# GpSimd's embedding gather sent between the second and the third step of a derivative

**Profile.** How to read it: one execution, slowest core, us unless ns; L and a number is a source line. 1 busy time by engine, 2 the same in 40 slices (tenths; PEclk the granted TensorE clock), 3 DMA queues, 4 the chain that set the end, 5 groups by cost and what they waited for, 6 DMA issues and landing times. The chain is left out here.

```text
span 693.5 us, 11707 instructions
## 1 busy us (share of the span) xinstructions
PE 576.2 (83%) x3061; PEld 387.1 (56%) x3061; DVE 466.7 (67%) x1334; ACT 288.9 (42%) x694; POOL 389.9 (56%) x478
## 2 busy tenths in 40 slices
PE   5688888888888999999999865157885888887897
PEld 3366666566666776534566654134553555555775
DVE  5478888887888775354688874324774777774676
ACT  1233333333333442233656432033663666665554
POOL 4466766666675644010026656777774773773671
PEclk9799999999999999999999775576998999998999
DMA  5100000000004995030001341299999999997996
GB/s 187 30 17 16 18 21 17 16 17 17 15 24 201 419 427 235 1 122 0 1 1 45 129 190 61 70 357 392 322 337 345 326 349 308 335 342 250 294 326 204
DMA packets 69191, 117.63 MB, mean 170 GB/s; under 512 B 7952, under 2 KB 58896, under 8 KB 66320
## 3 DMA queue, kind: packets, MB, share of 16 engines
q1 hardware_dynamic: 38112, 68.21, 27.0%
q0 software_dynamic: 10752, 29.37, 12.8%
q10 hardware_dynamic: 20272, 19.41, 8.1%
HBM read 54.05 MB, written 54.53 MB: 157 GB/s over the span
## 5 line engine op out<-in xcount | busy, mean ns | idle before, releaser
L506 POOL DMA_INDIRECT sorted_z<-big,sloti x96 | 95.0, 990 | 38.5 <-issue 32.1
L1029 DVE COPY w_d<-tab 128x387 f32 x144 | 72.9, 549 | 38.3 <-PE ps L1292 21.0
L1074 PE MATMUL ps<-ident,tab 128*128 128x128 f32 x384 | 59.7, 291 | 42.3 <-DVE tab L805 21.2
L1074 PEld LDWEIGHTS ps<-ident,tab 128*128 128x128 f32 x384 | 45.6, 148 | 64.1 <-DVE tab L805 31.3
L539 POOL DMA_INDIRECT big<-sorted_o,sloti x64 | 60.6, 947 | 36.5 <-issue 18.9
L673 ACT ACTIVATE w_v<-ps,w_d 64x128 f32<-64x128 f32 x144 | 52.2, 363 | 61.0 <-PE ps L1303 57.6
L1074 PE MATMUL ps<-ident,weights 128*128 128x128 f32 x288 | 50.7, 303 | 31.2 <-DMA weights<-sorted_z 31.2
L1292 PE MATMUL ps<-w_d,w_v 64*128 64x256 f32 x288 | 53.2, 448 | 18.5 <-ACT w_v L673 18.5
L441 POOL TENSOR_TENSOR tab<-tab 128x256 f32<-128x256 f32 x32 | 23.2, 726 | 79.5 <-DVE tab L802 79.5
L1105 PE MATMUL ps<-tab 128*128 128x256 f32 x256 | 65.5, 379 | 0.0
L1068 PE MATMUL ps<-weights,big 128*128 128x512 f32 x128 | 62.0, 608 | 0.5 <-ACT big L577 0.5
(11 more groups left out here) (179 smaller groups left out, 1213.0 us busy)
## 6 DMA issues: line engine op xcount, KB each, us to landing
sorted_z<-tab SPq DMA_DIRECT2D x12, 1536.0 KB, 22.2
weights<-sorted_z SPq DMA_DIRECT2D x72, 256.0 KB
sorted_o<-weights ACTq DMA_DIRECT2D x72, 256.0 KB, 4.9
tab<-big SPq DMA_DIRECT2D x32, 256.0 KB
big<-ffn_b SPq DMA_DIRECT2D x1, 4096.0 KB, 13.1
out<-tab SPq DMA_DIRECT2D x32, 128.0 KB
tab<-ffn_w SPq DMA_DIRECT2D x1, 3096.0 KB, 10.3
tab<-ffn_w2a SPq DMA_DIRECT2D x3, 1032.0 KB, 6.3
```

The lines of the kernel that those rows point to most:

```text
L506: pool.indirect_dma_start(out=sorted_z[r], out_offset=bass.IndirectOffsetOnAxis(ap=sloti[:, t, r:r + 1], axis=0), in_=z2_all[:, t, :], in_ ...
L1029: dve.tensor_copy(w_d[:, 2 * (s % WS) + h, :].rearrange("p (s m) -> p s m", s=3), tab3[:, :, bass.ds(s // TP * TSEG + leaf[2 * s + h] * SE ...
L1074: m = pe.transpose(dst[:, c * P:(c + 1) * P], src[:, c * step:(c + 1) * step], ident[:, :])
```

**Timings so far.**

| what | us |
|---|---|
| median of 3 runs (lowest to highest) | 692.64 (687.82 to 693.1) |
| the profiled execution's own time | 695.26 |
| span of the profile | 693.5 |
| busy in the span: TensorE, VectorE, ScalarE, GpSimd | 576.2, 466.7, 288.9, 389.9 |

**Reference program.**

```python
h = jnp.take(embeddings, x, axis=0)                 # 4096 tokens x 256
z = (h - mean(h)) / sqrt(var(h) + 1e-5)             # layernorm
keys, values = z @ Wk + bk, z @ Wv + bv
alr = 0.1 * sigmoid(z @ Wlr + blr)
# h1 = keys + silu(keys @ W1 + b1); pred = h1 + silu(h1 @ W2 + b2)
grads = jax.grad(lambda ps: sum(mean((_lmm(ps, keys) - values) ** 2, -1) * alr))(((W1, b1), (W2, b2)))
new_params = p * (1 - LR * WD) - LR * g / (sqrt(g * g) + EPS)      # for every p, g
h = h + _lmm(new_params, z @ Wq + bq)
h = h + fff_attention(layernorm(h))                 # three trees, softmax attention
```

**Change tried.** GpSimd's `a_body` for tile t sends the gather of tile t + 8 after the second step of d1, once `var_done` has counted the variance of tile t + 4. Before, it sent that gather after the third step of d1 and after the root of tile t + 4, which had itself waited for that variance. The third step and the root now stand behind the gather. Nothing else is changed.

```diff
                     pool.wait_ge(wt1_ready, 2 * t + 1)
                     pool.tensor_tensor(w1tmp[:, 0, :], u1_a[:, k % 2, :], w1tmp[:, 0, :], ALU.subtract).then_inc(wt1_ready, 1)
+                    if ok(t + 2 * U):
+                        pool.wait_ge(var_done, t + U + 1)
+                        gather_embedding(t + 2 * U)
                     pool.wait_ge(wt1_ready, 2 * t + 2)
                     wait_count(pool, da1_ready, t - U + 1)
                     pool.tensor_tensor(d1_a[:, k, :], s1_a[:, k % 2, :], w1tmp[:, 0, :], ALU.add).then_inc(d1_ready, 1)
                 if t >= 0 and ok(t + U):
                     root(t + U)
-                if t >= 0 and ok(t + 2 * U):
-                    gather_embedding(t + 2 * U)
                 if ok(t - 1):
```

**Predicted.** The prediction took a ring through VectorE, lengthened by GpSimd, to set the period. A gain of 0.25 us in each of 24 tiles gave 6 us: 692.6 - 6 = 686.6, say 687 us, range 679 to 694.

**After the run.** Run time went up by 0.82%.

The changed kernel is slower: 696.01 us (median of 23 runs) against 690.45 us, a ratio of 1.0082 with a 95% interval of 1.0064 to 1.0100. The prediction was 687 us, range 679 to 694. It started from 692.6 us, the median of the first 3 runs of the kernel before.

The account below looks back on a forecast made before the run.

Parts of the forecast that it names:

- the ring: Attention stage, tile after tile: VectorE's u1, h1, TensorE, ScalarE, five steps to da2, da1, next u1 set the 8.06 us period.
- the cost of the two engines' overlap: VectorE's first step with two SBUF operands took 1.02 us during the gather, 0.45 us in a late tile without one.
- the attention stage: The prediction's name for the stage whose loop sends a gather in 24 tiles.
- where the gather would run: On GpSimd from about 132.1 to 133.15 us, inside VectorE's idle gap and its PSUM step.
- by alternation, the first step ends 0.3 us sooner: VectorE's first two-SBUF-operand step ends near 134.25 instead of 134.56 us; gain 0.3 us, taken as 0.25 us per tile.
- its worst case in the sum: Per tile: if both VectorE and GpSimd exclude the other, the tile gains nothing; if neither does, 0.5 us.
- way to slower: Four GpSimd operations on VectorE's five steps; root and last sum each hold one more: 0.3 us per tile lost, 700 us.
- the class that was given 0.54: Whole kernel: measured time within 1% of before; faster by over 1% had 0.38, slower by over 1% 0.08.

**Why the prediction was wrong.**

**The main cause of the loss.** The tile's period in this stage is set by a ring through VectorE: its steps of one tile after another, with a fixed remainder for TensorE and ScalarE. The change lengthened one step of it. The first of VectorE's steps towards da2 that has two SBUF operands took 1.22 us instead of 1.02 us, because GpSimd held it through two operations in a row, the third step of d1 (the derivative's last step) and the root right behind it. No other step changed, the period rose from 8.06 to 8.26 us, and 24 tiles x 0.20 us = 4.8 us is the loss of 0.82% (5.6 us between the medians) within its interval. With the changed kernel's root (the inverse square root on one column) alone moved behind GpSimd's two bias sums the first step took 0.74 us, the period 7.78 us and the kernel 0.992 of before.

**Right: the ring and the cost of the two engines' overlap.** The prediction said that VectorE's ring sets the period and that the gather holds a two-operand step of VectorE. In the kernel before, the changed one and five variants of the order and the wait, the period less VectorE's four steps that GpSimd can hold is 4.92 us, while the sum of the four ranges from 2.65 to 3.37 us. The prediction's name for the stage, the attention stage, is wrong: this is the first stage, with the gradients, and attention comes later. The Trainium skill, page "SBUF — State Buffer", section "Who interferes with whom", says that a VectorE instruction with two SBUF inputs contends with a GpSimd instruction that reads SBUF, and that one with at most one SBUF input, outside the 2-port modes, does not. The trace agrees: 1.22 us against 0.42 us for the step with a PSUM operand, beside the same GpSimd operation; without the wait, where that operation was already running when the PSUM step was issued, the PSUM step took 0.42 us too.

**Right: where the gather would run.** It was forecast at about 132.1 to 133.15 us, 1.9 us behind the start of d1's first step in that tile; it ran 2.0 us behind it, within VectorE's gap and its PSUM step, and held nothing. VectorE's time under the gather (0.60 us of the first step) was indeed given back.

**Wrong: the term "by alternation, the first step ends 0.3 us sooner".** The prediction let VectorE's waiting step in when the third step of d1 had ended, with the root taking its turn after that. From this term it took a gain of 0.25 us per tile, 6 us in 24 tiles. The root went first. VectorE's step was issued at 135.55 us, the third step ended at 136.00 us, the root at 136.52 us and the VectorE step at 136.77 us: 0.80 us held, where the gather had held it for 0.60 us. Another run shows the same overtaking: with the root put between the two sums, the second step waited for the first sum and for the root (1.35 us instead of 0.83 us), and the kernel took 1.0072 of before. With a sum behind the third step instead, the waiting step was let in and took 0.74 us, close to the 0.71 us that the forecast had implied (134.25 less 133.54). So the gain of 0.3 us turned into a loss of 0.2 us, 4.8 us in 24 tiles. The forecast had left open what the root would do, but its worst case in the sum was no gain; only the way to slower had the root hold anything more, and there one more step.

**Missed: the wait and the order only lose together.** The wait for the variance puts 0.51 us of idle time ahead of the gather, where 0.16 us stands without it, and so moves the third step and the root later against VectorE. Without the wait the same order took 686.09 us against 689.45 (ratio 0.9954, first step 0.87 us). With the wait alone, in the old order, it took 686.83 us against 689.45 (ratio 0.9962): the later gather lets VectorE's first step through (0.43 us), which is issued 0.1 us behind the gather's start instead of 0.35 us, and the last sum holds the scalar step instead (0.81 us). Each half gains about 0.4%, and the two together lose 0.8%. With the wait left out and the root behind the two sums the kernel took 678.86 us against 690.54 (ratio 0.9835). This also removed the first explanation tried here, that the period follows the length of GpSimd's chain: with the wait alone that chain grew to 6.12 us from 5.84 us, and the period fell.

**The strongest way to slower was half right.** It had the root and the last sum each hold one more step, 0.3 us per tile and 700 us. The root did hold VectorE, though not one more step but the same first step for longer; the last sum did not (the scalar step stayed at 0.34 us), and it was 0.2 us per tile. The chance of 0.08 was for a loss of over 1%, and 0.82% stayed just under that bound, in the class that was given 0.54. The range did not allow for it: its upper end, 694 us, is 0.2% above the 692.6 us from which the forecast started.

**Open.** Why the root got ahead of a waiting VectorE step is not shown. That it has one column and the sums 256 is not enough: behind the third step of d1 and behind the first sum the root got ahead of a step that had waited 0.39 us and 0.51 us, but behind the last sum it did not. There, with the early wait and without it, a step that had waited 0.62 us and 0.51 us went on when the sum ended, and the root took 0.75 us instead of 0.56 us. So its place in the stream matters, by a rule that these runs do not show. One sum overtook as well, where VectorE's step had been issued only 0.05 us ahead of it.

**What to carry to other kernels.**

Moving a GpSimd operation into another engine's gap moves everything behind it out of that gap: write down, for the new order, which GpSimd operation runs at the moment each two-operand VectorE step is issued, and do not assume that the engines take turns. Two GpSimd operations back to back can hold one VectorE step for both; a small one behind a large one cost 0.48 us per tile here, and none where it stood behind the last sum. A wait that looks free on an engine with idle time still shifts its operations against the critical engine by some tenths of a microsecond, and the sign of that shift has to be read step by step.

**What was not expected of the hardware.**

- A GpSimd operation on one column per partition (0.56 us) got ahead of a VectorE instruction that had been waiting 0.39 us and 0.51 us when it began; a sum on 256 columns let in one that had waited 0.40 us. The same one-column operation, put behind the last sum, let in steps that had waited 0.62 us and 0.51 us and took 0.75 us itself.
- VectorE's step with one tile operand and a scalar per partition (0.34 us alone) was held to 0.81 us by a GpSimd sum, so it contends as well, which the kernel before does not show. The page "SBUF — State Buffer" of the Trainium skill, section "Who interferes with whom", has `tensor_scalar` among the operations that can enter a two-port mode and then contend.
- The gather does not hold VectorE from the very start that the profile gives it. VectorE's first step, issued 0.12 us behind the start of the gather, took 0.42 us, and the gather held the next step instead; issued 0.35 us behind it, the first step was held to 1.02 us.
